# Softmax sums of a self-attention kept in four lanes of 32 rows, inverted there and spread by fp32r products

## The chip, the cores and the metric

The kernel runs on one core of one Trainium2 chip. The metric is the device time of one execution in microseconds (us), the median of three runs. TensorE is called PE below (PEld is its weight load), VectorE DVE, ScalarE ACT and GpSimd POOL.

## The reference

Four batch elements of 512 tokens with 160 channels pass through two blocks. The first is a cross-attention to 77 context rows with 20 heads of 8. The second is a transformer block with 20 heads of 64: a self-attention over the 512 tokens, a cross-attention to the context, and a gated feed-forward layer. The change lies in the self-attention alone:

```python
def _attention(x, ctx, wq, wk, wv, wo, bo):      # x = ctx = layer norm of the tokens
    q = (x @ wq).reshape(B, N, HEADS, DHEAD).transpose(0, 2, 1, 3)
    k = (ctx @ wk).reshape(B, M, HEADS, DHEAD).transpose(0, 2, 1, 3)
    v = (ctx @ wv).reshape(B, M, HEADS, DHEAD).transpose(0, 2, 1, 3)
    sim = jnp.einsum('bhid,bhjd->bhij', q, k) * SCALE
    attn = jax.nn.softmax(sim, axis=-1)
    out = jnp.einsum('bhij,bhjd->bhid', attn, v)
    out = out.transpose(0, 2, 1, 3).reshape(B, N, INNER)
    return out @ wo + bo
```

## The kernel before

Each engine has its own instruction stream, written by hand; semaphores tie them together (`need_at(signal, n)` waits). PSUM has eight banks of 128 x 512 numbers.

The self-attention runs over 40 **groups** g: element b = g // 10, pair of heads p = g % 10. Every engine's loop over g has two **halves**, and a half has a slot for other work, `fill(b, k)`, with k = 2p in the first half and k = 2p + 1 in the second. So an element has 20 halves, k = 0 to 19. On PE a half is: two score products for the row maxima (`leading_scores`, banks 0 and 1), eight pairs of score products with the keys on the rows (`key_scores`, banks 2 to 5), the projection of later keys (first half) or queries (second half, bank 7), the fill, half of the products with the values (`mix_values`, bank 6), and last `sum_keys` (first half) or `turn_max` (second half), both in bank 7. Products in fp32r are one instruction, products in fp32 are two (two passes), which is why counts in the trace double.

What the change touches:

- **Maxima.** DVE reduces the leading scores to `nmax` (L1260). `turn_max` (L1870) turns the four blocks of `nmax` into rows in bank 7, DVE copies them to `mrow` (L1266), and the fourth product of each `key_scores` group (L1862) subtracts them. PE starts the next group's first L1862 only when `mrow_ready` allows.
- **Sums.** POOL adds the exponentials over the key blocks into `ksum`. `sum_keys` (L1909) multiplies it with a 0/1 column, so that one row of bank 7 per head holds that head's 512 sums. DVE adds the bank to `sums` (L1284, L1287).
- **Inverse.** After seven pairs (`EARLY`) and after the tenth, `turn_sum_rows` (L1916) turns `sums` so that queries lie on the partitions, DVE inverts the few columns in use (`invert`, L1294), and `spread_inverse` (L1923) multiplies a broadcast column with the identity, so that a bank holds the inverse sums of a pair, 64 equal rows for each head. DVE multiplies the head outputs `attnT` with it (`scale_heads`, L1300).
- **Where in the element.** The early inverse is taken at k = 15 and spread at k = 16 to 19 (two pairs of heads in banks 2 and 3 a half, one at k = 19). The late one is taken at k = 1 of the next element and spread at k = 3 (two pairs) and k = 4 (one). At k = 2 and 3 DVE also takes the layer norm's statistics, and at k = 7 to 10 its columns.

PE's `emptied(b, k)` holds back the next `key_scores` until DVE and ACT have emptied banks 2 and 3 of what the fill of half k put there:

```python
for g in range(G + 4):
    b, p = divmod(g, PAIRS)
    row_max(g + 1, 2); row_max(g + 1, 3)
    key_rest(g + 2)
    fill(b, 2 * p)
    add_sums(g - 1)
    row_max(g + 2, 0); row_max(g + 2, 1)
    query_rest(g + 3)
    fill(b, 2 * p + 1)
    max_rows(g + 1)
```

This is DVE's loop (one statement a line in the kernel): what a fill adds at an odd k stands ahead of `max_rows`, the copy for which PE's next scores wait.

## Time and profile before

| | |
|---|---|
| median of 3 runs | 1252.99 us (1250.91 to 1253.5) |
| the profiled execution | 1252.52 us, of it span 1250.8 us |
| PE busy | 1160.8 us, 93% |
| DVE busy | 793.7 us, 63% |
| ACT, POOL busy | 496.1 and 495.9 us, 40% each |
| mean granted PE clock | 0.973 |

A share is that of the whole span, which has three stages: the first block until about 260 us, the self-attention until about 935 us, and the cross-attention and feed-forward part until the end. The numbers of a half are read from the timeline, where the start of a row to the start of the next is what an operation costs PE; the duration printed with a row also holds the end of its pipeline, which overlaps the next.

### The profile page before, as it was taken

Reading aid. Unit: us, or ns where it says so; the run is one execution under the profiler, and the core shown is the slowest. Engines: PE = TensorE matmul, PEld = TensorE weight load, DVE = VectorE, ACT = ScalarE, POOL = GpSimd, SP = SyncE. Lnnn points to the kernel's source line nnn. Section 1 sums busy time; section 2 is a strip of 40 time slices with the busy share of each in tenths; the row PEclk is TensorE's granted clock in tenths of the full one; section 3 lists DMA queues with packets and bytes.
Section 4 is the critical chain, followed back from the end, with each engine's and each line's share of the span. In section 5 each row is a group of like instructions: output and inputs, shape, how many; then the busy total and the mean of one; then the engine's idle time right before and its main releaser. Section 6 shows DMA issues by size and latency. Waiting matters only on the chain.

```text
span 1250.8 us, 19053 instructions
## 1 busy us (share of the span) xinstructions
PE 1160.8 (93%) x7508; PEld 729.3 (58%) x7508; DVE 793.7 (63%) x1543; ACT 496.1 (40%) x723; POOL 495.9 (40%) x288
## 2 busy tenths in 40 slices
PE   6789888889999999999999999999988999998898
PEld 5334443355556665556655566555565676776677
DVE  5454657676776566655667555675218877878584
ACT  2446454444444333443344432344224435343211
POOL 5425362408744444443445546444403333122000
PEclk9699898899999999999999999999998999999899
DMA  6010101000000000000000000002000000000001
GB/s 136 1 44 1 43 1 53 1 1 1 1 2 1 1 1 1 1 21 2 1 1 1 22 1 1 1 1 85 1 24 12 12 12 1 1 1 1 1 11 32
DMA packets 17718, 16.68 MB, mean 13 GB/s; under 512 B 4427, under 2 KB 15071, under 8 KB 17631
## 3 DMA queue, kind: packets, MB, share of 16 engines
q1 hardware_dynamic: 15200, 13.84, 4.1%
q10 hardware_dynamic: 2431, 1.63, 0.5%
q8 instruction: 61, 1.00, 0.3%
q14 instruction: 26, 0.21, 0.1%
HBM read 14.15 MB, written 1.31 MB: 12 GB/s over the span
## 4 chain that ended last, share of the span: by engine, by line
PE 80%; DVE 11%; issue 5%; ACT 3%; DMA 1%; POOL 0%; SPq 0%; POOLq 0%; DVEq 0%; ACTq 0%
PE scores L1898 10%; PE scores L1858 9%; PE scores L1492 5%; PE scores L1534 4%; PE scores L1840 4%; PE scores L2078 4%; PE scores L1931 4%; PE scores L1862 3%; PE scores L1923 3%; PE scores L1493 3%; PE scores L1494 3%; PE scores L1495 3%; PE scores L2156 3%; PE scores L2144 3%; PE scores L1909 3%
## 5 line engine op out<-in xcount | busy, mean ns | idle before, releaser
L1260 DVE TENSOR_REDUCE nmax<-scores 128x2 f32<-128x1024 f32 x160 | 195.2, 1220 | 57.0 <-PE scores L1840 56.8
L833 ACT ACTIVATE prob<-scores 128x1024 f32<-128x1024 f32 x108 | 105.7, 1026 | 169.0 <-PE scores L1862 169.0
L620 POOL TENSOR_TENSOR ksum<-prob 128x1024 f32<-128x1024 f32 x27 | 64.9, 2402 | 239.2 <-PE scores L1909 198.0
L672 ACT ACTIVATE attnT<-scores 13x512 f32<-13x512 f32 (+2 forms) x142 | 83.7, 589 | 186.1 <-PE scores L1898 91.7
L644 POOL TENSOR_TENSOR prob<-prob,inv 128x616 f32<-128x616 f32 x40 | 50.8, 1269 | 194.2 <-DVE inv L1409 194.2
L1898 PE MATMUL scores<-prob,vals 128*64 128x512 f32 x432 | 104.0, 602 | 0.0
L833 ACT ACTIVATE probT<-scores 128x1024 f32<-128x1024 f32 x52 | 51.0, 1026 | 84.5 <-PE scores L1862 84.5
L1840 PE MATMUL scores<-k_hi,q_hi 64*128 64x512 f32 x320 | 72.3, 446 | 2.2 <-DVE nmax L1260 1.2
L1858 PE MATMUL scores<-q_hi,k_hi 64*128 64x512 f32 x320 | 64.9, 399 | 7.4 <-issue 6.7
L620 POOL TENSOR_TENSOR ksum<-probT 128x1024 f32<-128x1024 f32 x13 | 31.3, 2406 | 93.9 <-PE scores L1909 93.9
L1862 PE MATMUL scores<-mrow,ones_r 64*128 64x512 f32 x320 | 65.2, 401 | 3.0 <-DVE mrow L1266 3.0
L624 POOL TENSOR_TENSOR ksum<-ksum,prob 128x1024 f32<-128x1024 f32 x27 | 64.3, 2383 | 5.0 <-ACT prob L833 3.0
L627 POOL TENSOR_TENSOR ksum<-ksum,prob 128x1024 f32<-128x1024 f32 x27 | 64.8, 2399 | 2.1
L672 ACT ACTIVATE heads_room<-scores 128x512 f32<-128x512 f32 x60 | 35.9, 598 | 75.0 <-PE scores L2156 48.9
L1858 PE MATMUL scores<-q_lo,k_hi 64*128 64x512 f32 x320 | 64.1, 393 | 0.0
L1858 PE MATMUL scores<-q_hi,k_lo 64*128 64x512 f32 x320 | 64.0, 393 | 0.0
L1023 DVE TENSOR_TENSOR probT<-scores,prob 73x512 f32<-73x512 f32 x60 | 40.9, 682 | 35.4 <-PE scores L1534 26.3
L1287 DVE TENSOR_TENSOR sums<-scores,sums 128x512 f32<-128x512 f32 x36 | 24.9, 692 | 57.2 <-PE scores L1909 57.2
L587 POOL TENSOR_TENSOR q_rn<-n2g,minus_half 128x20 f32<-128x20 f32 (+1 forms) x7 | 53.6, 7660 | 9.2 <-DVE n2g L1053 9.2
L1840 PEld LDWEIGHTS scores<-k_hi,q_hi 64*128 64x128 f32 x320 | 30.0, 184 | 46.7 <-issue 38.6
L1266 DVE CAST mrow<-scores 65x512 fp32r<-65x512 f32 x40 | 27.4, 685 | 45.8 <-PE scores L1870 45.5
L672 ACT ACTIVATE vals<-scores 128x512 f32<-128x512 f32 (+5 forms) x72 | 36.8, 511 | 41.6 <-PE scores L1814 15.2
(326 smaller groups left out, 2720.7 us busy)
## 6 DMA issues: line engine op xcount, KB each, us to landing
resid<-x ACTq DMA_DIRECT2D x4, 320.0 KB, 7.2
w2v<-L_xattn_a_wv SPq DMA_DIRECT2D x1, 1280.0 KB, 7.0
w2k<-L_xattn_a_wk SPq DMA_DIRECT2D x1, 1280.0 KB, 5.6
out<-attnT SPq DMA_DIRECT2D x4, 320.0 KB, 2.5
wo<-L_xattn_a_wo SPq DMA_DIRECT2D x1, 800.0 KB, 5.0
w2o<-L_xattn_a_wo SPq DMA_DIRECT2D x1, 800.0 KB, 7.2
w_room<-L_xattn_a_wq SPq DMA_DIRECT2D x2, 320.0 KB, 3.1
w_room<-L_xattn_a_wq SPq DMA_DIRECT2D x8, 80.0 KB, 3.0
```

Of the source, the lines that this page charges most:

```text
L587: nc.gpsimd.tensor_tensor(q_rn[:, lo:hi], n2g[:, lo:hi], minus_half[:, lo:hi], ALU.pow)\
L620: nc.gpsimd.tensor_tensor(total, a[:, 0:2 * BANK], a[:, 2 * BANK:4 * BANK], ALU.add)\
L624: nc.gpsimd.tensor_tensor(total, total, c[:, 0:2 * BANK], ALU.add).then_inc(ksum_step.up(), 1)
L627: nc.gpsimd.tensor_tensor(total, total, c[:, 2 * BANK:4 * BANK], ALU.add)\
L672: nc.scalar.activation(out, in_, ACT.Copy, scale=scale).then_inc(done.up(), 1)
L833: nc.scalar.activation(ring[(2 * g + c // 2) % 3][:, half:half + 2 * BANK], two, ACT.Exp)\
L1260: nc.vector.tensor_reduce(nmax[:, g % 2, i, 0:D1 + 1:D1], scores[:, 0:2, :], X, ALU.max, negate=True)\
L1492: mm(out, w[0][:, c], n_hi[:, n, :], start=True, stop=False)
L1840: last = mm(bank[h], q_hi[half, g % QK, i * P:(i + 1) * P], k_hi[half, g % QK, :], start=True, stop=True)
L1858: mm(out[h], k[half, g % QK, keys_c], q[half, g % QK, :], start=(n == 0), stop=False)
L1862: last = mm(out[h], ones_r[half, :], mrow[half, :], start=False, stop=True)
L1898: last = mm(bank[6][half, :], vals[:, c, (2 * p + h) * D1:(2 * p + h + 1) * D1], ring[(2 * g + c // 2) % 3][:, at:at + BANK], start=(c == ...
```

## The change

- `sum_keys` makes four products of 32 columns of the 0/1 matrix and 256 queries instead of two of 64 columns and 512 queries. Bank 7 then holds, in four lanes of 32 rows, first half of the queries for the first and the second head of the pair, then the second half. `add_sums` adds 256 columns instead of 512, with 1e-30 added on the first of a set.
- `turn_sum_rows` is gone. `invert` takes the reciprocal of all 128 x 256 of `sums` in place, rounds it to fp32r (`inv_hi`) and keeps the rest (`inv_lo`).
- `spread_inverse` multiplies a kept 0/1 matrix `take`, made once by ACT, with `inv_hi` and `inv_lo`, from the upper or lower 64 rows, each 256 columns wide: bank 2 gets the first half of the queries of two pairs, bank 3 the second half. `scale_heads` follows that layout.
- `turn_max` is a product in fp32r with an fp32r identity instead of an fp32 transposition; `nmax` is kept in fp32r with one more column.
- Since banks 2 and 3 are now both in use in k = 4 and 15, the first block's last projection moves from k = 4 and 13 to k = 13 and 14, and one value product of the next element from k = 19 to k = 15.

```diff
             def add_sums(g):
-                if g % PAIRS == 0:
-                    nc.vector.tensor_copy(sums[:, :], bank[7]).then_inc(sum_added.up(), 1)
+                if g % PAIRS in (0, EARLY):
+                    if g:
+                        need_at(inv_ready, 2 * (g // PAIRS) + (g % PAIRS == EARLY))
+                    nc.vector.tensor_scalar(sums[:, 0:BANK // 2], bank[7][:, 0:BANK // 2], 1e-30, None, ALU.add)\
+                        .then_inc(sum_added.up(), 1)
                 else:
                     need_at(sum_added, g)
-                    nc.vector.tensor_tensor(sums[:, :], bank[7], sums[:, :], ALU.add).then_inc(sum_added.up(), 1)
+                    nc.vector.tensor_tensor(sums[:, 0:BANK // 2], bank[7][:, 0:BANK // 2], sums[:, 0:BANK // 2], ALU.add)\
+                        .then_inc(sum_added.up(), 1)
-            def invert(b, late, one):
-                need_at(sum_tr, 2 * b + late + 1)
-                for half in range(2):
-                    last = nc.vector.reciprocal(rnat[:, :, half, lo:hi], turned[:, :, half, lo:hi])
-                last.then_inc(rnat_ready.up(), 1)
+            def invert(b, late):
+                nc.vector.reciprocal(half, half).then_inc(inv_step.up(), 1)
+                nc.vector.tensor_copy(inv_hi[:, :], half).then_inc(inv_step.up(), 1)
+                nc.vector.tensor_tensor(inv_lo[:, :], half, inv_hi[:, :].bitcast(F32), ALU.subtract)\
+                    .then_inc(inv_ready.up(), 1)
...
             def turn_max(g):
-                    last = nc.tensor.transpose(bank[7][0:D1 + 1, i * P:(i + 1) * P], nmax[:, g % 2, i, :], ident[:, :])
+                    last = mm(bank[7][0:D1 + 2, i * P:(i + 1) * P], nmax[:, g % 2, i, :], ident_r[:, :],
+                              start=True, stop=True)
...
             def sum_keys(g):
-                for h, half in enumerate(halves):
-                    last = mm(bank[7][half, :], one_col[:, D1 - 1 - p:2 * D1 - 1 - p], ksum[:, h, :],
-                              start=True, stop=True)
+                for n in range(2 * 2):
+                    part, h = divmod(n, 2)
+                    last = mm(bank[7][lane[n], 0:BANK // 2], one_col[:, D1 - 1 - p % EARLY:D1 - 1 - p % EARLY + LANE],
+                              ksum[:, h, part * BANK // 2:(part + 1) * BANK // 2], start=True, stop=True)
-            def spread_inverse(b, p, one):
-                need_at(rnat_ready, 2 * b + (1 if p < EARLY else 2))
-                for i in range(RT):
-                    for h, half in enumerate(halves):
-                        last = mm(one[half, i * P:(i + 1) * P], rnat[:, i, h, p:p + 1].broadcast_to([P, D1]),
-                                  ident[:, :], start=True, stop=True)
-                last.then_inc(rinv_tr.up(), 1)
+            def spread_inverse(b, p, n):
+                need_at(inv_ready, 2 * b + (1 if p < EARLY else 2))
+                for i in range(n):
+                    for part in (inv_hi, inv_lo):
+                        for q, half in enumerate(halves):
+                            last = mm(bank[2 + q][:, i * BANK // 2:(i + 1) * BANK // 2],
+                                      take[half, (p + i) % EARLY, :, :].rearrange("p h m -> p (h m)"), part[half, :],
+                                      start=(part is inv_hi), stop=(part is inv_lo))
+                    last.then_inc(rinv_tr.up(), 1)
```

PE's order in the first spreading half of element 0 (k = 16), from the last key projection to the next score product. Before:

```order
L1495 MATMUL scores<-n_tail,wk_tail 128x512
L1923 MATMUL scores<-ident,rnat 64x128 x16
L1898 MATMUL scores<-probT,vals 64x512 x4
L1909 MATMUL scores<-ksum,one_col 64x512 x2
L1840 MATMUL scores<-k_hi,q_hi 128x512 x2
```

Now, the same stretch of PE (`take` is the 0/1 matrix, and a row is one call here, so an fp32 call counts once):

```order
L1531 MATMUL scores<-n_tail,wk_tail 128x512
L1960 MATMUL scores<-inv_hi,take 128x256 x2
L1960 MATMUL scores<-inv_lo,take 128x256 x2
L1960 MATMUL scores<-inv_hi,take 128x256 x2
L1960 MATMUL scores<-inv_lo,take 128x256 x2
L1935 MATMUL scores<-probT,vals 64x512 x4
L1948 MATMUL scores<-ksum,one_col 32x256 x4
L1876 MATMUL scores<-k_hi,q_hi 128x512 x2
```

Sixteen fp32 products of 128 columns give way to eight fp32r products of 256, and the two sum products to four that are half as wide; nothing else has moved in this half.

DVE's order in element 0 from the second half of group 7 (k = 15) to the next half, before:

```order
L1248 SCALAR_TENSOR_TENSOR q_lo<-scores,q_hi 128x512
L1294 RECIPROCAL rnat<-scores 128x4x7 x2
L1266 CAST mrow<-scores 65x512
L1260 TENSOR_REDUCE nmax<-scores 128x2 x2
L1254 TENSOR_TENSOR k_lo<-scores,k_hi 128x512
L1300 TENSOR_TENSOR attnT<-scores,attnT 128x512 x2
```

DVE there now:

```order
L1272 SCALAR_TENSOR_TENSOR q_lo<-scores,q_hi 128x512
L1323 RECIPROCAL sums<-sums 128x256
L1325 CAST inv_hi<-sums 128x256
L1327 TENSOR_TENSOR inv_lo<-sums,inv_hi 128x256
L1290 CAST mrow<-scores 65x512
L1284 TENSOR_REDUCE nmax<-scores 128x2 x2
L1278 TENSOR_TENSOR k_lo<-scores,k_hi 128x512
L1336 TENSOR_TENSOR attnT<-scores,attnT 128x2x256 x2
```

Three wider operations stand where two narrow reciprocals stood, ahead of the `mrow` copy; the scaling keeps its place and its size.

## Rows read from the trace of the kernel before

**Rows 1.** The page: the chain that ended last, its share by engine.

```profile
PE 80%; DVE 11%; issue 5%; ACT 3%; DMA 1%; POOL 0%; SPq 0%; POOLq 0%; DVEq 0%; ACTq 0%
```

**Rows 2.** Busy time in one element of the self-attention (stretch, length, engines, PE clock).

```profile
400.00:562.00 162.00, 159.42 (x1042) 99.08 (x1044) 100.00 (x149) 63.16 (x83) 72.54 (x31) 1.00 0.02 5
```

**Rows 3.** Timeline of PE, element 0, k = 16 (start, duration, engine, line).

```profile
392.86 1.97 PE L1923 MATMUL scores<-ident,rnat 128*64 128x128 f32 x32
394.65 1.89 PE L1898 MATMUL scores<-probT,vals 128*64 128x512 f32 x8
396.37 1.03 PE L1909 MATMUL scores<-ksum,one_col 128*64 128x512 f32 x4
397.33 0.50 PE L1840 MATMUL scores<-k_hi,q_hi 64*128 64x512 f32 x2
397.67 0.39 PE L1858 MATMUL scores<-q_hi,k_hi 64*128 64x512 f32 x2
397.90 0.40 PE L1858 MATMUL scores<-q_hi,k_lo 64*128 64x512 f32 x2
```

**Rows 4.** Timeline of PE and DVE, element 0, k = 17 and 19.

```profile
402.36 1.36 DVE L1300 TENSOR_TENSOR attnT<-scores,attnT 128x512 f32<-128x512 f32 x2
402.81 1.89 PE L1898 MATMUL scores<-prob,vals 128*64 128x512 f32 x8
404.63 0.65 PE L1870 MATMUL scores<-ident,nmax 128*65 128x128 f32 x4
405.21 0.50 PE L1840 MATMUL scores<-k_hi,q_hi 64*128 64x512 f32 x2
405.32 0.69 DVE L1266 CAST mrow<-scores 65x512 fp32r<-65x512 f32 x1 [1.60 <-PE scores L1870]
...
418.04 1.09 PE L1923 MATMUL scores<-ident,rnat 128*64 128x128 f32 x16
418.97 1.46 PE L1898 MATMUL scores<-probT,vals 128*64 128x512 f32 x6
```

**Rows 5.** Timeline of the first block: four lanes of 32 columns, 512 columns wide.

```profile
68.79 0.62 PE L1547 MATMUL scores<-vals,one_col 128*32 128x512 f32 x2
69.25 0.60 PE L1547 MATMUL scores<-vals,one_col 128*32 128x512 f32 x2
```

**Rows 6.** Timeline of PE: fp32r value products of 256 columns, one after the other.

```profile
687.76 0.28 PE L1811 MATMUL scores<-wv_hi,n_hi 128*128 128x256 f32 x1
687.88 0.28 PE L1812 MATMUL scores<-wv_lo,n_hi 128*128 128x256 f32 x1
```

**Rows 7.** DVE groups by line and form (busy, mean ns).

```profile
L1409 DVE RECIPROCAL inv<-sum 128x8 f32<-128x8 f32 x40 | 8.1, 203 | 1.4
L1090 DVE RECIPROCAL inv<-sum 128x80 f32<-128x80 f32 x4 | 2.6, 653 | 0.1
L949 DVE TENSOR_TENSOR n_lo<-cols,n_hi 128x128 fp32r<-128x128 f32 x48 | 14.9, 310 | 1.6
```

**Rows 8.** Timeline of DVE, element 1, k = 3.

```profile
456.92 0.69 DVE L1266 CAST mrow<-scores 65x512 fp32r<-65x512 f32 x1
```

**Rows 9.** PE groups by line: the turned sums (busy, mean ns, idle before).

```profile
L1916 PE MATMUL scores<-ident,sums 128*128 128x128 f32 x32 | 4.8, 274 | 0.9 <-DVE sums L1287 0.9
```

**Rows 10.** Timeline of PE: fp32r products of 78 columns, four row lanes, weight loads.

```profile
204.03 0.42 PEld L1571 LDWEIGHTS scores<-krep,k_hi 32*128 32x128 f32 x12
204.37 0.20 PEld L1571 LDWEIGHTS scores<-krep,k_lo 32*128 32x128 f32 x4
```

**Rows 11.** Timeline of PE, element 1, k = 7: a wait at the layer norm's columns.

```profile
489.59 0.50 PE L1858 MATMUL scores<-q_hi,k_hi 64*128 64x512 f32 x2 [0.70 <-issue]
```

**Rows 12.** Timeline of DVE, element 3, k = 15.

```profile
866.37 1.23 DVE L1260 TENSOR_REDUCE nmax<-scores 128x2 f32<-128x1024 f32 x1 [0.69 <-PE scores L1840]
869.44 0.69 DVE L1266 CAST mrow<-scores 65x512 fp32r<-65x512 f32 x1 [1.42 <-PE scores L1870]
```

**Rows 13.** Timeline of DVE, element 0, k = 15.

```profile
389.24 0.69 DVE L1266 CAST mrow<-scores 65x512 fp32r<-65x512 f32 x1 [2.08 <-PE scores L1870]
```

More of the change, by code:

```diff
@@ L103, in build @@
         w2q = split_weight("w2q", INNER)
+        with ExitStack() as norm_time:
+            nrows = norm_time.enter_context(nc.sbuf_tensor("nrows", [P, 2, 2 * P], F32))
+            cols = norm_time.enter_context(nc.sbuf_tensor("cols", [P, 2, P], F32))
+        inv_hi = sb("inv_hi", [P, BANK // 2], F32R)
+        inv_lo = sb("inv_lo", [P, BANK // 2], F32R)
+        norm_rest = sb("norm_rest", [P, 2 * P])
+        with ExitStack() as first_time:
+            sx = first_time.enter_context(nc.sbuf_tensor("sx", [P, 2, RT * H, 1 + NIP], F32))
+            vip_mask = first_time.enter_context(nc.sbuf_tensor("vip_mask", [P, 2, H, NIP], F32))
+            vipT = first_time.enter_context(nc.sbuf_tensor("vipT", [P, 2, LANE + H * NIP], F32))
+        take = sb("take", [P, EARLY, 2, D1], F32R)
+        take_rest = sb("take_rest", [P, (2 * RT * H * (1 + NIP) + 2 * H * NIP + 2 * (LANE + H * NIP)) - EARLY * 2 * D1])
+        rows_of_heads = sb("rows_of_heads", [P, EARLY, 2])
         w0_room = sb("w0_room", [P, 4, ET, C])
@@ L842, in fill @@
                     turned_heads(B - 1, 1, bank[3])
+                if b == 0 and k == 15:
+                    act.wait_ge(a0n_ready.handle, B)
+                    act.wait_ge(vout_mm.handle, B)
+                    nc.scalar.activation(take[:, :, :, :], rows_of_heads[:, :, :].unsqueeze(3)
+                                         .broadcast_to([P, EARLY, 2, D1]), ACT.Copy).then_inc(take_ready.up(), 1)
                 if element(b) and 7 <= k <= 10:
@@ L852, in fill @@
                     value_copy(b + 1, 0, k - 13, bank[3])
-                if element(b + 1) and k == 19:
-                    value_copy(b + 1, 0, 3, bank[3])
+                if element(b + 1) and k == 15:
+                    value_copy(b + 1, 0, 3, bank[2])
             for g in range(G + 4):
@@ L1297, in scale_heads @@
-            def scale_heads(b, p, one):
-                need_at(rinv_tr, PAIRS * b + p + 1)
-                need_at(at_evac, PAIRS * b + p + 1)
-                nc.vector.tensor_tensor(attnT[:, p, :], one, attnT[:, p, :], ALU.mult).then_inc(at_scaled.up(), 1)
+                    nc.vector.tensor_tensor(sums[:, 0:BANK // 2], bank[7][:, 0:BANK // 2], sums[:, 0:BANK // 2], ALU.add)\
+                        .then_inc(sum_added.up(), 1)
+            def invert(b, late):
+                n = 2 * b + late
+                half = sums[:, 0:BANK // 2]
+                need_at(sum_added, PAIRS * b + (PAIRS if late else EARLY))
+                nc.vector.reciprocal(half, half).then_inc(inv_step.up(), 1)
+                need_at(inv_step, 2 * n + 1)
+                nc.vector.tensor_copy(inv_hi[:, :], half).then_inc(inv_step.up(), 1)
+                need_at(inv_step, 2 * n + 2)
+                nc.vector.tensor_tensor(inv_lo[:, :], half, inv_hi[:, :].bitcast(F32), ALU.subtract)\
+                    .then_inc(inv_ready.up(), 1)
@@ new lines, in scale_heads @@
+            def scale_heads(b, p, n):
+                need_at(rinv_tr, PAIRS * b + p + n)
+                need_at(at_evac, PAIRS * b + p + n)
+                for q in range(2):
+                    part = attnT[:, p:p + n, q * BANK // 2:(q + 1) * BANK // 2]
+                    last = nc.vector.tensor_tensor(part, bank[2 + q][:, 0:n * BANK // 2].rearrange("p (n q) -> p n q", n=n), part,
+                                                   ALU.mult)
+                last.then_inc(at_scaled.up(), 1)
```

86 lines of the change are left out of this document (36 added, 50 removed).

## The prediction

> **What bounds the kernel now.** I read the page first: PE holds 80% of the chain that ended last, DVE 11% [rows 1]. Then the busy time by stage, since a share over the span hides where the limit lies: in one element of the self-attention PE works 159 of 162 us at the full granted clock (1.00, so 2.4 GHz), DVE 100, POOL 73 and ACT 63 [rows 2]. So PE's instruction stream is the bound there, and a microsecond taken from it counts unless another engine is late at that place. Which places those are I read from the timeline, half by half: a row's start to the next row's start is PE's price, and the bracket behind a DVE row tells how long DVE had waited for PE.
>
> At k = 17 DVE waits 1.60 us before it may copy `mrow` [rows 4], at k = 15 2.08 us [rows 13]. At k = 3 there is no bracket: the copy at 456.92 follows DVE's scaling and statistics at once [rows 8]. At k = 7 and 9 PE itself waits for the layer norm's columns (0.70 us in the example) [rows 11]. Those are the places where a faster PE only waits longer.
>
> **The change, part by part.**
>
> *Sums, 40 times.* The old step costs 0.96 us (396.37 to 397.33) [rows 3]. Eight value products of 512 columns, two side by side, take 1.72 (394.65 to 396.37) [rows 3], 0.43 for each pass of 512 columns, so of the 0.96 two passes are 0.86 and 0.10 is the step to another division of the array: the value products take 1.82 up to `turn_max` [rows 4] but 1.72 up to `sum_keys`, which uses the same 64-column division. In the first block four lanes of 32 columns pass 512 columns in 0.46 (68.79 to 69.25) [rows 5], so four lanes do run together. New: two passes of 256 columns, 0.43 to 0.46, a step into the 32-column division, 0.10, and out of it, 0.10: 0.64. Gain 0.32 x 40 = **12.8 us**; 17 if the added step were free, 9 if it cost 0.20.
>
> The Trainium skill (TensorEngine Tiling (Array Packing), Key Properties) says that a change of tiling mode drains TensorE. This speaks against the change, which adds such a step to every sum and behind every spread; the row's 0.10 agrees that there is a price, a small one; at twice that the 64 added steps would take 6.4 us more from the gain.
>
> *Spreading, 16 times two pairs of heads.* Old: 1.79 (392.86 to 394.65) [rows 3]. New: four pairs of fp32r products of 256 columns, upper and lower rows side by side. Two such with 512 columns start 0.23 apart (397.67, 397.90) [rows 3], and whole-array products of 256 columns with a full weight load start 0.12 apart [rows 6]; so 4 x 0.12 = 0.48 and the added step to the value products' division, 0.10. Gain 1.79 - 0.58 = 1.21. The three at k = 3 of elements 1 to 3 gain next to nothing, since DVE had no idle time ahead of that copy [rows 8]; I leave them 0.1 each. 13 x 1.21 + 3 x 0.1 = **16.0 us**.
>
> *Spreading, 8 times one pair.* Old 0.93 (418.04 to 418.97) [rows 4], new 0.24 + 0.10; gain 0.59 x 8 = **4.7 us**.
>
> Does DVE keep up at k = 17? Its scaling ends at 403.72 (402.36 + 1.36) [rows 4] and depends on `q_lo` before it, not on the spread, which becomes shorter. PE would end `turn_max` 1.2 to 1.4 us earlier than 405.21, at about 403.9. So DVE's 1.60 us shrinks to 0.2, and no wait arises. Next late there is the scaling, whose result PE needs before the next `key_scores`: 0.1 us of room.
>
> *The turned sums, 8 times.* 4.8 us busy in all, 0.6 each, and 0.9 of waiting ahead of the last ones [rows 9]. Up to 0.2 of each 0.6 is the pipeline's end, beside which the next product already runs; so 0.4. For 7 of them 0.4 x 7 + 0.9 = **3.7 us**; the eighth is in the next item but one.
>
> *The inversion on DVE, 8 times.* The trace has no reciprocal of 256 a partition, but 8 take 203 ns and 80 take 653 [rows 7]: 6.25 ns for each more, so 653 + 176 x 6.25 = 1.75 us. A subtraction of 128 columns into fp32r takes 310 ns [rows 7]; 128 more at 1 ns each (`mrow`'s 512 take 0.69 [rows 4], so 0.38 for 384 more) make it 0.44, and the rounding no more. Together 2.6 us instead of 0.5, ahead of the `mrow` copy. At k = 15 of elements 0 to 2 DVE has 2.08 us of idle time there besides those 0.5 [rows 13], and PE gets a value product more (0.93, four steps of 0.23) less the turned sums: no wait, by about 0.5 us. The room at k = 1 is similar, with a projection beside it on PE. At k = 15 of element 3 there is no such cover: the last maximum ends at 867.60 [rows 12], the inversion at 870.2, `mrow` at 870.9 instead of 870.13 (869.44 + 0.69) [rows 12]. **Loss 0.7 us**, with the turned sums' gain inside.
>
> *Maxima in fp32r, 40 times.* Old 0.58 (404.63 to 405.21) [rows 4], two steps of division in it. No fp32r product of 128 columns is in the trace. From below: 256 columns at 0.12, so 0.06 each. From above: 78 columns in four lanes, twelve of them in 0.34 (204.03 to 204.37) [rows 10], three rounds of 0.113; if all of it is streaming, 128 columns take 0.186. So four cost 0.24 to 0.74 where now about 0.4 is spent between the steps: a gain of 0.2 or a loss of 0.3. The 256-column row is the nearer in form (whole array, one product after another), so I take a gain of 0.15, in 28 halves (not at k = 7 and 9 of four elements, k = 3 of three, and element 3's k = 15, where DVE decides): **4.2 us**.
>
> *The rest.* Moving the value product and the two projections adds no work. ACT's one `take` stands at k = 15 of element 0, with the value copies behind it; with 896 columns at the 1 ns each of DVE's copies it is an estimated 0.9 us, hidden by the value products and the 1.72 us of `mix_values` on PE, and without that cover it costs 0.9 once. Its waits, for the last element's first-block results, were met a half before. Two small DVE operations in the opening cost up to **0.3 us**. A narrower add shortens DVE by 40 x 0.27 us, off the path. POOL's sums and the DMA queues are untouched.
>
> **Sum.** 12.8 + 16.0 + 4.7 + 3.7 - 0.7 + 4.2 - 0.3 = 40.4 us. From the profiled execution's 1252.5 us this leaves 1212 us; the median of the runs is 0.5 us above that execution, no more than their spread.
>
> **The rivals.**
>
> 1. *DVE takes the place of PE in the spreading halves.* The room at k = 17, 19, 15 and 1 is only 0 to 0.5 us. If the scaling with its new layout or the inversion is a few tenths slower, each such half loses some of its gain. At a loss of 0.8 us in 16 halves (four an element): 1225 us. For it: the small rooms. Against: the operations read and write as many columns as before.
> 2. *The maxima are slower in fp32r*, at the upper bound of 0.186: loss of 0.3 instead of a gain of 0.15 in 28 halves, and up to 0.1 in others: 1225 us.
> 3. *Weight loads are not hidden in the spreads.* If the load for a row half waits for the product before it in the same rows, a pair costs a load beside its stream, 0.11 more (the load's own rounds of 0.113 [rows 10]): 4 x 0.11 x 13 + 2 x 0.11 x 8 = 7.5 us less, 1220 us. Against: [rows 6], where a full load and 256 columns fit in 0.12. The Trainium skill (TensorE: Matmul & The Clock Gate, The mechanism) states that a load overlaps products in flight only where the row group differs; by that rule this rival would hold, and the 0.12 of same-row products disagrees.
> 4. *The inversion decides.* It stands ahead of `mrow` in seven halves. It is slower than before from the point at which each one holds PE for 40 / 7 = 5.8 us beyond its room, so at 8.9 us instead of 2.6, 3.4 times what the two reciprocal rows give; at 10 us for each the kernel takes 1260 us. Against: 176 more elements would have to cost over six times as much each as the 72 between the two rows.
> 5. *Better than forecast*: free added steps and the lower bound of the maxima: 17 instead of 12.8, and 2.5 more: 1205 us, or less where a wait that I do not see goes too.
>
> **How the numbers follow.** The forecast (1206 to 1219) has 0.59, rival 1 0.16, rival 2 0.07, rival 3 0.05, rival 5 0.08, rival 4 0.03, and 0.02 are for no change. The range takes in rivals 1 to 3 with some more, and the low end: 1203 to 1228. All cases but the last two are faster by far more than 0.2%, about what a measurement can tell here: faster 0.95, same 0.02, slower 0.03.
>
> **What would show it.** Right: the sum products followed 0.6 to 0.7 us later by the next scores; the eight spreading products 0.5 us long; a reciprocal of 1.75 us; no PE wait at k = 16 to 19; DVE's bracket ahead of `mrow` near 0.2 at k = 17 and gone at k = 3; the waits at k = 7 and 9 longer by about what `turn_max` gains. Wrong: PE idle before L1862's successor or before the scores in the spreading halves (rival 1), a `turn_max` step over 0.6 (rival 2), pairs of spreads 0.2 apart (rival 3), or a fall of the granted clock below 1.00 where PE now waits.

## The result, and the profile after

The changed kernel takes 1220.2 us, the median of four runs (1216.03 to 1222.36), beside 1252.2 us (1250.91 to 1253.5) for the kernel before on the same chip: a ratio of 0.9739, 95% interval 0.9723 to 0.9754. The forecast was 1212 us, range 1203 to 1228. The profiled execution took 1220.49 us, 1218.8 of it span. So 32 us were gained where 40.4 were forecast, and the question is where the other 8 are.

The chain of the page first, to be read against [rows 1]:

```profile
PE 77%; DVE 13%; issue 5%; ACT 3%; DMA 0%; POOL 0%; SPq 0%; POOLq 0%; DVEq 0%; ACTq 0%
```

PE has lost share of the chain to DVE. The next row is the busy time in the same twenty halves as [rows 2], which are now 9 us shorter (stretch, length, then PE, PEld, DVE, ACT and POOL with their instructions, then PE's clock):

```profile
395.00:548.40 153.40, 149.55 (x960) 90.09 (x956) 102.63 (x153) 63.58 (x84) 73.08 (x32) 1.00 0.02 5
```

Before, PE was idle for 2.6 of 162 us; now for 3.85 of 153.4, with DVE busier than it was. The stage is still PE's, but no longer so purely.

**Steps that came as forecast.** Timeline of PE in the changed kernel: the step to the next scores behind `turn_max` and behind `sum_keys`, and the spreading at element 3's k = 17.

```profile
827.19 0.46 PE L1906 MATMUL scores<-ident_r,nmax 128*66 128x128 f32 x4
827.58 0.50 PE L1876 MATMUL scores<-k_hi,q_hi 64*128 64x512 f32 x2
...
831.30 1.94 PE L1935 MATMUL scores<-prob,vals 128*64 128x512 f32 x8
833.17 0.64 PE L1948 MATMUL scores<-ksum,one_col 128*32 128x256 f32 x8
833.74 0.49 PE L1876 MATMUL scores<-k_hi,q_hi 64*128 64x512 f32 x2
...
852.17 0.39 PE L1960 MATMUL scores<-inv_hi,take 64*128 64x256 f32 x2 [0.24 <-issue]
852.36 0.31 PE L1960 MATMUL scores<-inv_lo,take 64*128 64x256 f32 x2
852.48 0.31 PE L1960 MATMUL scores<-inv_hi,take 64*128 64x256 f32 x2
852.60 0.30 PE L1960 MATMUL scores<-inv_lo,take 64*128 64x256 f32 x2
852.83 1.94 PE L1935 MATMUL scores<-prob,vals 128*64 128x512 f32 x8
854.70 0.46 PE L1906 MATMUL scores<-ident_r,nmax 128*66 128x128 f32 x4
```

`turn_max` takes 0.39 (827.19 to 827.58) instead of 0.58 [rows 4]. The sums take 0.57 instead of 0.96 [rows 3], but the value products ahead now take 1.87 up to the sums (831.30 to 833.17) instead of 1.72 to 1.77 before: the step into the 32-column division. The spread takes 0.66 (852.17 to 852.83) instead of 1.79 [rows 3]; its first pair takes 0.19, the next two 0.12 each, and the last with the step out 0.23. The value products behind it take 1.87 (852.83 to 854.70), where behind the old spread they took 1.82 [rows 4].

**Element 3, k = 15.** Timeline of DVE and POOL, then of PE, in the changed kernel, where [rows 12] showed `mrow` copied at 869.44, 1.84 us behind the last maximum:

```profile
837.50 1.74 DVE L1323 RECIPROCAL sums<-sums 128x256 f32<-128x256 f32 x1
838.91 2.36 POOL L642 TENSOR_TENSOR ksum<-ksum,prob 128x1024 f32<-128x1024 f32 x1
839.28 2.14 DVE L1325 CAST inv_hi<-sums 128x256 fp32r<-128x256 f32 x1
841.45 0.42 DVE L1327 TENSOR_TENSOR inv_lo<-sums,inv_hi 128x256 fp32r<-128x256 f32 x1
841.80 0.68 DVE L1290 CAST mrow<-scores 65x512 fp32r<-65x512 f32 x1
842.53 0.80 PE L1898 MATMUL scores<-mrow,ones_r 64*128 64x512 f32 x2 [2.75 <-DVE mrow L1290]
843.12 0.63 PE L1894 MATMUL scores<-q_hi,k_hi 64*128 64x512 f32 x2
843.55 0.63 PE L1894 MATMUL scores<-q_hi,k_lo 64*128 64x512 f32 x2
...
846.24 3.06 PE L1935 MATMUL scores<-probT,vals 128*64 128x512 f32 x8
849.24 0.64 PE L1948 MATMUL scores<-ksum,one_col 128*32 128x256 f32 x8
```

The reciprocal took the forecast 1.74 us. The rounding behind it, on which the forecast spent 0.44 at most, took 2.14: it began at 839.28 while POOL's addition ran, and ended at 841.42, 0.15 after that addition's end (838.91 + 2.36 = 841.27). PE waited 2.75 us for `mrow`. Then products that start 0.23 apart elsewhere started 0.43 apart, and the eight value products took 3.00 us instead of 1.87. The granted clock of that stretch says why (columns as above, the clock third from the end):

```profile
842.50:849.00 6.50, 6.47 (x28) 3.69 (x28) 3.53 (x4) 2.05 (x2) 0.00 (x0) 0.53 0.00 0
849.00:853.00 4.00, 3.76 (x36) 2.31 (x36) 0.48 (x2) 1.96 (x2) 2.87 (x2) 1.00 0.00 0
```

For 6.5 us after the wait PE ran at about the lower of its two levels (0.53, near 1.2 of 2.4 GHz), then at the upper one again. The repeat of the changed kernel shows the same wait and the same stretch.

**The late inversion of element 2**, at k = 1 of element 3, has the same trouble in its subtraction. Timeline of the changed kernel:

```profile
735.85 1.59 POOL L565 TENSOR_TENSOR w2q_lo<-w_room,w2q_hi 128x640 fp32r<-128x640 f32 x1
736.08 1.65 DVE L1327 TENSOR_TENSOR inv_lo<-sums,inv_hi 128x256 fp32r<-128x256 f32 x1
738.02 0.50 PE L1894 MATMUL scores<-q_hi,k_hi 64*128 64x512 f32 x2 [1.27 <-DVE resid L1345]
```

The subtraction takes 0.42 in the rows above, but 1.65 here, until 737.73; POOL's operation, here a split of weights for the next block, ended at 737.44. PE waited 1.27 us.

**Half steps 7 and 9**, where PE's wait was to grow, as [rows 11] showed it with 0.70. Timeline of the changed kernel, element 1, k = 7:

```profile
473.98 2.36 POOL L642 TENSOR_TENSOR ksum<-ksum,prob 128x1024 f32<-128x1024 f32 x1
474.57 1.85 DVE L966 CAST n_hi<-cols 128x128 fp32r<-128x128 f32 x1
477.29 0.50 PE L1894 MATMUL scores<-q_hi,k_hi 64*128 64x512 f32 x2 [0.91 <-issue]
```

The wait is 0.91 us. The rounding of the columns (`n_hi`) takes 1.85 us and ends at 476.42, again just behind POOL's addition (476.34). The groups by line show that this is no rare row, and that the reciprocal is not touched by it (busy, mean ns of one):

```profile
L1323 DVE RECIPROCAL sums<-sums 128x256 f32<-128x256 f32 x8 | 13.9, 1744 | 0.0
L966 DVE CAST n_hi<-cols 128x128 fp32r<-128x128 f32 x48 | 24.1, 501 | 1.7
```

The mean of the 48 `n_hi` hides two prices: 0.23 us for most, 1.8 to 2.1 at k = 7 and 9. The kernel before has the same group with the same mean, 497 ns, so the evidence was there beforehand, in a row that the forecast did not use.

The Trainium skill (SBUF — State Buffer, Who interferes with whom) states that DVE and GpSimd share a pair of ports, which whoever issues first holds for a whole instruction: a DVE copy or cast in a two-port mode, and a DVE instruction with two SBUF inputs beside a GpSimd one that reads SBUF, block or are blocked; a DVE instruction with one SBUF input outside those modes isn't. The trace agrees: the cast (2.14) and the two-input subtraction (1.65) end just behind POOL's operation, and the reciprocal with its one input takes 1.74 us whatever POOL does. That the cast is in a two-port mode is not shown directly, but its rate fits: away from POOL it takes 0.23 us for 128 columns and 0.29 for 256, the two-operand instruction of experiment 2 0.29 and 0.43.

**Half by half.** Half steps are measured between like instructions, here and below from the first projection product of a half on PE to that of the next. So measured, the kernel gained 28.5 of its 32.0 us of span in the 78 half steps from the first projections of the self-attention (at 251 us before) to those in element 3's k = 14, 1.2 ahead of them (where executions differ by as much) and only 2.3 from there to the end. Element 3's sums of k = 14 and of k = 16 stand 16.07 us apart (833.17 to 849.24), before 12.65.

### The profile page after: what moved, and what is told of

Its sections match the earlier page's. It is cut to its first block, busy times and chain, and to the rows that moved or that the text cites. A ratio compares the mean times of both kernels' runs of the same rounds, so it can differ in the third digit from the quotient of the medians.

```text
span 1218.8 us, 18355 instructions
## 1 busy us (share of the span) xinstructions
PE 1121.5 (92%) x7156; PEld 695.1 (57%) x7156; DVE 806.9 (66%) x1561; ACT 496.5 (41%) x724; POOL 496.4 (41%) x288
## 4 chain that ended last, share of the span: by engine, by line
PE 77%; DVE 13%; issue 5%; ACT 3%; DMA 0%; POOL 0%; SPq 0%; POOLq 0%; DVEq 0%; ACTq 0%
PE scores L1935 10%; PE scores L1894 9%; PE scores L1528 5%; PE scores L1570 4%; PE scores L1876 4%; PE scores L2108 4%; PE scores L1898 3%; PE scores L1969 3%; PE scores L1530 3%; PE scores L1529 3%; PE scores L1531 3%; PE scores L2186 3%; PE scores L2174 3%; PE scores L2195 2%; PE scores L1948 2%
## 5 line engine op out<-in xcount | busy, mean ns | idle before, releaser
L1284 DVE TENSOR_REDUCE nmax<-scores 128x2 fp32r<-128x1024 f32 x160 | 195.5, 1222 | 63.8 <-PE scores L1876 63.6
L1935 PE MATMUL scores<-probT,vals 128*64 128x512 f32 x208 | 51.5, 617 | 0.0
L2174 PE MATMUL scores<-vals,heads_room 64*128 64x77 f32 x640 | 45.1, 280 | 5.5 <-DVE prob L1433 3.0
L1935 PEld LDWEIGHTS scores<-prob,vals 128*64 128x64 f32 x432 | 26.3, 136 | 41.4 <-issue 36.7
```

Source lines behind the costliest of these rows:

```text
L1284: nc.vector.tensor_reduce(nmax[:, g % 2, i, 0:D1 + 1:D1], scores[:, 0:2, :], X, ALU.max, negate=True)\
L1935: last = mm(bank[6][half, :], vals[:, c, (2 * p + h) * D1:(2 * p + h + 1) * D1], ring[(2 * g + c // 2) % 3][:, at:at + BANK], start=(c == ...
L2174: last = mm(bank[h][:, i * NT:(i + 1) * NT], qcol2[half, g % 2, i * P:(i + 1) * P], kT2[half, p, b * NT:(b + 1) * NT], start=True, stop=True)
```

## The experiments

Each ratio is to the kernel before on the same chip, with its 95% interval. All stand on the changed kernel, if not said otherwise. The kernel before took 1251.7 to 1253.0 us on the chips used, so the times of two runs can be set beside each other to about 1 us. The diffs show the lines that matter and leave out others, such as the raising of semaphores.

**The changed kernel again.**

> The changed kernel itself, so that the others of this set stand beside it on one chip. Every theory: 1216 to 1222 us, 0.974 of before.

Measured: 1220.79 us, 0.9749 [0.9736, 0.9763]. This is the base of the runs below.

**1. Another instruction for the rounding.** My first theory was that the form of the copy makes it wait for POOL.

```diff
-nc.vector.tensor_copy(inv_hi[:, :], half)
+nc.vector.scalar_tensor_tensor(inv_hi[:, :], half, 1.0, half, ALU.mult, ALU.max)
```

> Edit: inv_hi is rounded by a two-operand operation (max of the inverse with itself) instead of a copy; same result. Theory A (DVE's fp32 copy from SBUF to SBUF has to wait until POOL's running addition ends, and that wait is what holds mrow at element 3, k = 15): inv_hi takes about 0.42 us in all eight places instead of 0.29 to 2.14, PE's wait for mrow there falls from 2.75 us to about 1.0, the granted clock stays at 1.00 behind it, and the kernel takes 4 us less than the changed one, about 1216. Rival B (the 1.74 us reciprocal is what is too long there, the rounding's wait is hidden): the wait stays above 2 us, the time within 1 us of the changed kernel.

Measured: 1219.77 us, 0.9738 [0.9723, 0.9754]: no change. Timeline of this run, element 3, k = 15:

```profile
836.69 2.35 POOL L642 TENSOR_TENSOR ksum<-ksum,prob 128x1024 f32<-128x1024 f32 x1
837.08 2.24 DVE L1325 SCALAR_TENSOR_TENSOR inv_hi<-sums 128x256 fp32r<-128x256 f32 x1
840.44 0.50 PE L1898 MATMUL scores<-mrow,ones_r 64*128 64x512 f32 x2 [2.85 <-DVE mrow L1290]
```

The new instruction also ends just behind POOL's addition (839.04) and takes 2.24 us; PE waits 2.85. My theory fell in this form, and the numbers are those of rival B, but not for its reason: the rounding's wait is not hidden. The new instruction reads its one operand twice from SBUF, and by the rule of the Trainium skill quoted above that is the other way of meeting POOL, so the exchange could not have helped.

**2. The same in all roundings**, the layer norm's included, in the changed kernel and in the kernel before (`n_tail` is rounded in the same way).

```diff
-nc.vector.tensor_copy(n_hi[:, n, rows], to[:, 0, :])
+nc.vector.scalar_tensor_tensor(n_hi[:, n, rows], to[:, 0, :], 1.0, to[:, 0, :], ALU.mult, ALU.max)
```

> Edit: as the run with inv_hi, and the layer norm's n_hi and n_tail are rounded in the same way. Theory A: n_hi takes about 0.3 us everywhere instead of 1.8 to 2.0 in the eight places at k = 7 and 9, PE's waits of 0.64 to 1.6 us there go, and the kernel takes 7 to 10 us less than with inv_hi alone, about 1208. Rival B: these places wait for the chain of five operations as such; 2 us less at most.

> Edit: the kernel before, with the layer norm's n_hi and n_tail rounded by the two-operand operation; nothing of the change. Theory A (the copy waits for POOL): n_hi 0.3 us everywhere, PE's waits at k = 7 and 9 gone, 6 to 9 us less than before, ratio 0.993 to 0.995. Rival B: ratio 0.999 to 1.001.

Measured: 1224.16 us, 0.978 [0.9767, 0.9793], and on the kernel before 1255.37 us, 1.0028 [1.0018, 1.0038]. Both are 0.3% slower, the first in part by the clock (last section). The roundings still took 1.9 to 2.1 us at k = 7 and 9, the instruction is a few hundredths longer, and PE's waits there grew to about 1.06 and 0.84 us. Both expectations missed, for the same reason.

**3. The reciprocal earlier.** In element 3 it comes ahead of the second `row_max`, in DVE's idle time; the exchanged roundings of 2 stay.

```diff
 row_max(g + 2, 0)
+if g == G - PAIRS + EARLY:
+    need_at(sum_added, g)
+    nc.vector.reciprocal(sums[:, 0:BANK // 2], sums[:, 0:BANK // 2])
 row_max(g + 2, 1)
```

> Edit: as the run with all rounded by the two-operand operation, and in element 3 the early reciprocal stands ahead of the half's second row maximum, where DVE was idle for 0.86 us. If the rest of PE's wait for mrow there (about 1.0 us) comes from the reciprocal's length: the wait falls to 0.5 or less and the kernel takes 0.5 to 1 us less than that run. Rival (the later row maximum then holds the next leading scores as long): no change.

Measured: 1227.59 us, 0.9787 [0.9764, 0.9811]; no gain over the 1224.16 of 2 can be told. The six executions lie apart, two at 1220.3 and 1221.0 (mean granted clock 0.971), four at 1227.5 to 1228.8 (0.964 or 0.965), and the profiled one is of the four. Its timeline, element 3, k = 15:

```profile
841.25 0.95 DVE L1329 SCALAR_TENSOR_TENSOR inv_hi<-sums 128x256 fp32r<-128x256 f32 x1
842.00 2.42 POOL L642 TENSOR_TENSOR ksum<-ksum,prob 128x1024 f32<-128x1024 f32 x1
842.23 2.47 DVE L1331 TENSOR_TENSOR inv_lo<-sums,inv_hi 128x256 fp32r<-128x256 f32 x1
```

The rounding now meets the end of one of POOL's operations (0.95 us), and the subtraction behind it meets the next one whole: 2.47 us, until 844.70, with POOL done at 844.42. PE's wait was to fall to 0.5 us or less and is 2.48. Here an earlier start only chose which of the chain's instructions met POOL.

**4. POOL's additions in halves of 512 columns.** If DVE waits for the operation that runs, it waits half as long. All three additions of a group are cut so.

```diff
-nc.gpsimd.tensor_tensor(total, total, c[:, 0:2 * BANK], ALU.add)
+nc.gpsimd.tensor_tensor(total[:, 0:BANK], total[:, 0:BANK], c[:, 0:BANK], ALU.add)
+nc.gpsimd.tensor_tensor(total[:, BANK:], total[:, BANK:], c[:, BANK:2 * BANK], ALU.add)
```

> Edit: the changed kernel with each of POOL's three additions of 1024 columns cut in two of 512; DVE is not touched. Theory A (a copy waits for the POOL operation that is running): inv_hi and n_hi wait at most 1.3 us instead of up to 2.1, since a running operation now lasts about 1.2; the kernel takes 3 to 6 us less than the changed one. Rival C (the copy is slow there for itself, whatever POOL runs): n_hi stays at 1.8 and the time within 1 us, or rises.

Measured: 1227.31 us, 0.9805 [0.9793, 0.9818]. The single rounding did become shorter: `n_hi` at k = 7 took 1.03 us instead of 1.85, and element 3's `inv_hi` 1.3 instead of 2.14. So what DVE waits for is POOL's running operation, and its length counts. But the instructions behind it then met the next operation: PE's wait at k = 7 went from 0.91 to 1.18, and at element 3's k = 15 it was 2.88. In this execution the clock also fell at k = 7 of elements 0 and 1 and at k = 9 of element 3 (0.86 to 0.87 over the half). The wait was not shortened in this way; what PE waits for must not stand behind such an instruction.

**5. Two terms of the forecast by themselves.** First the maxima in fp32 again.

```diff
-last = mm(bank[7][0:D1 + 2, i * P:(i + 1) * P], nmax[:, g % 2, i, :], ident_r[:, :], start=True, stop=True)
+last = nc.tensor.transpose(bank[7][0:D1 + 2, i * P:(i + 1) * P], nmax[:, g % 2, i, :].bitcast(F32), ident[:, :])
```

> Edit: turn_max turned back to an fp32 transposition, all else as changed. If the maxima's gain is PE time on the path (0.39 instead of 0.58 us a step, in 28 to 30 halves), the kernel takes 5 to 6 us more than the changed one, about 1226. Rival (DVE's mrow copy decides in most second halves, so the faster turn is hidden): within 2 us of the changed one.

Measured: 1224.27 us, 0.978 [0.9767, 0.9794], 3.5 us (1224.27 - 1220.79) slower than the changed kernel. Timeline of PE in this run, a `turn_max` and what follows it:

```profile
831.01 0.63 PE L1906 MATMUL scores<-ident,nmax 128*66 128x128 f32 x4
831.57 0.50 PE L1876 MATMUL scores<-k_hi,q_hi 64*128 64x512 f32 x2
```

The step is 0.56 again instead of 0.39. Set against the repeat of the changed kernel, 19 second halves are 0.16 to 0.19 longer and three (k = 15 of elements 0 to 2) 0.06 to 0.09, together 3.5 us. Not longer are the twelve that the forecast left out, but neither are k = 1 of elements 1 to 3, k = 3 and 11 of element 0 and the very first half, so its 28 halves were too many; the 3.5 lie between what I expected and the rival's 2. Besides, the clock moved both ways by as much: in this execution it did not fall at element 3's k = 15, where the sums of k = 14 and k = 16 stand 13.55 us apart instead of 16.00, but k = 9 and 10 of element 2 took 0.5 us more and the stretch behind the last sums 349.5 instead of 347.6.

Then the sums without their step to another division of the array: two products of 64 columns over the first 256 queries. It leaves out the second half of the queries and the sums by heads.

```diff
-for n in range(2 * 2):
-    part, h = divmod(n, 2)
-    last = mm(bank[7][lane[n], 0:BANK // 2], one_col[:, ...], ksum[:, h, part * BANK // 2:...])
+for h, half in enumerate(halves):
+    last = mm(bank[7][half, 0:BANK // 2], ones[:, 0:D1], ksum[:, h, 0:BANK // 2], start=True, stop=True)
```

> Edit: sum_keys as two products of 64 columns of ones and the first 256 queries instead of four of 32 columns. It leaves out the second half of the queries and adds every head into one sum, so its output is not the reference's. Streaming is the same (two passes of 256 columns), only the step into the 32-column division goes. If that step costs 0.10 us and is why a sum came out at 0.67 rather than the halved 0.53: 0.10 x 40 = 4 us less than the changed kernel. Rival (the four lanes as such are slower, or the step is free): either the step from the value products to the next scores falls by 0.2 and more, or not at all and the time stays within 1 us.

Measured: 1213.58 us, 0.9688 [0.9671, 0.9705]. Timeline of PE in this run, value products, sums, next scores:

```profile
826.15 1.94 PE L1935 MATMUL scores<-prob,vals 128*64 128x512 f32 x8
827.92 0.60 PE L1947 MATMUL scores<-ksum,ones 128*64 128x256 f32 x4
828.45 0.49 PE L1876 MATMUL scores<-k_hi,q_hi 64*128 64x512 f32 x2
```

The value products take 1.77 up to the sums instead of 1.87, the sums 0.53 instead of 0.57: 0.14 a sum, 5.6 us for forty, of the 7.2 by which the run is faster than the changed kernel. (In this execution element 2's k = 9 was also 0.9 us shorter: its clock did not fall, 1.00 instead of 0.84; nor did it fall at element 3's k = 15, which gave 2.6 us; the stretch behind the last sums was 2.0 longer.) Of the 0.14, 0.10 lie ahead of the sums and are the step into the 32-column division, as forecast. The other 0.04 lie in the sums. The run takes away the four lanes together with the step, so it does not tell whether the lanes or the step out of them cost these.

**6. The rounding later.** What was learnt in 1 to 4 leaves one way: do the rounding and the subtraction where POOL is done and nothing waits for DVE. Only the reciprocal stays ahead of the `mrow` copy; the other two come behind the next group's first `row_max`. First at element 3's k = 15 alone, then in all eight inversions.

```diff
 row_max(g + 1, 2)
+for late in (0, 1):
+    at = g - 1 - (0 if late else EARLY)
+    if at % PAIRS == 0 and element(at // PAIRS - late) and put_off(at // PAIRS - late, late):
+        round_inverse(at // PAIRS - late, late)
 row_max(g + 1, 3)
```

> One inversion is cut in two: in element 3's half step 15 only the reciprocal (1.74 us) stays ahead of the copy to mrow, and the rounding and the subtraction come behind the next row_max, by when GpSimd's additions have ended. All is computed as in the changed kernel. Theory A (what the prediction lacked is the 2.56 us of rounding and subtraction at this one place, 2.14 of it a wait for GpSimd, and the lower clock that followed it): TensorE's wait for mrow falls from 2.75 us to at most 0.4, the granted clock of the stretch behind it stays 1.00, the half step falls from 8.91 to about 6, and the kernel takes 1215 to 1216 us against 1220.5. Rival B (the chain only moves: the spreading products of half step 16 or the third leading scores now wait for the same rounding): the half steps 15 and 16 together stay within 0.5 us of what they were, 1220 us. Rival C (the clock falls there for another reason, and keeps falling without the wait): the wait goes, but the products stay 0.43 us apart; 1218 us.

Measured: 1217.14 us, 0.9717 [0.9703, 0.973]. Timeline of this run, and PE's clock in the stretch behind:

```profile
837.13 1.74 DVE L1323 RECIPROCAL sums<-sums 128x256 f32<-128x256 f32 x1
838.53 2.40 POOL L642 TENSOR_TENSOR ksum<-ksum,prob 128x1024 f32<-128x1024 f32 x1
838.79 0.62 DVE L1290 CAST mrow<-scores 65x512 fp32r<-65x512 f32 x1
839.47 0.50 PE L1911 MATMUL scores<-mrow,ones_r 64*128 64x512 f32 x2
840.46 0.62 DVE L1334 CAST inv_hi<-sums 128x256 fp32r<-128x256 f32 x1
841.11 0.43 DVE L1336 TENSOR_TENSOR inv_lo<-sums,inv_hi 128x256 fp32r<-128x256 f32 x1
841.69 0.39 PE L1973 MATMUL scores<-inv_hi,take 64*128 64x256 f32 x2 [0.57 <-DVE inv_lo L1336]
844.22 0.64 PE L1961 MATMUL scores<-ksum,one_col 128*32 128x256 f32 x8
```

```profile
839.40:844.00 4.60, 3.97 (x29) 2.09 (x28) 4.43 (x7) 1.94 (x2) 1.53 (x1) 1.00 0.00 0
```

`mrow` is copied at once behind the reciprocal, PE's bracket of 2.75 us is gone, the rounding still meets the end of POOL's addition (840.93) but takes only 0.62, the subtraction 0.43, the clock stays at 1.00, and the sums of k = 14 and k = 16 stand 11.42 us apart (832.80 to 844.22) instead of 16.07. That is 4.65 us, theory A of the expectation, and it has two parts. In experiments 1 to 5 the wait was there too (2.48 to 2.88 us in the six runs on the changed kernel): in four of these executions the clock did not fall behind it and the distance was 13.4 to 13.7, in two it fell and the distance was 14.95 and 15.8. So the wait costs some 2.2 us, and the fall of the clock, where it comes, another 1.3 to 2.4; of rival B only 0.57 us is seen, ahead of the first spread (841.69), and no run bears out rival C. The total moved by 3 to 4 us: besides, in this execution the clock fell at k = 9 of element 3 (0.88, and 9.72 us instead of 8.81, then 7.81 instead of 7.29), and did not fall at k = 9 of element 2 (1.00, and 9.74 us instead of 10.62).

> The same cut in all eight inversions; nothing is left out. Theory A: besides what the cut in element 3's half step 15 gives, the wait of 1.27 us in its half step 1, where the subtraction took 1.65 us beside GpSimd, goes too; the other six were hidden. 1214 to 1215 us. Rival B (as before, the later rounding delays the spreading or the sums): 1219 to 1222 us, with new waits of TensorE for inv_lo at half steps 3 and 16 or for sums at half step 16.

Measured: 1213.76 us, 0.9686 [0.9673, 0.97]. Element 3's k = 1 fell from 9.44 to 7.91 us; the k = 1 of elements 1 and 2 from 8.27 to 7.91, which I had called hidden, and k = 15 of elements 0 to 2 by 0.09 each. Together the roundings' place cost 4.65 + 1.53 + 0.71 + 0.27 = 7.2 us, and the kernel is 7.0 faster than in its own repeat (1220.79). Of it 6.3 us are what the forecast lacked at these places (4.25 + 1.46 + 0.56, see the section on the prediction); by the rest these halves are now better than forecast.

Timeline of the second run, element 3, k = 1:

```profile
736.66 0.74 DVE L1334 CAST inv_hi<-sums 128x256 fp32r<-128x256 f32 x1
737.33 1.56 POOL L569 TENSOR_TENSOR w2q_tail<-w2q_tail,w_room 128x640 fp32r<-128x640 f32 x1
737.44 1.73 DVE L1336 TENSOR_TENSOR inv_lo<-sums,inv_hi 128x256 fp32r<-128x256 f32 x1
```

The subtraction there still waits for POOL (1.73 us), and the half step is as short (7.91) as in elements 1 and 2, where the two operations took 0.28 and 0.42 or 0.43. So what paid is the place behind the `mrow` copy; whether POOL was idle there did not matter.

**7. The columns later too.** The same at k = 7 and 9 with the layer norm: only the two writes of `cols` stay ahead of `mrow`, PE waits for these alone, and the rounding, its rests and the next normalised rows follow the next `row_max`.

```diff
-if norm and 7 <= k <= 10:
+if norm and k in (7, 9):
+    put_columns(l, k - 7, bank[3])            # writes cols, raises cols_done
+if norm and k in (8, 10):
     norm_columns(l, k - 7, bank[3])
...
 row_max(g + 1, 2)
+if element(b) and p in (4, 5):
+    split_columns(b + 1, 2 * p - 8)           # n_hi, n_lo, n_tail
+    norm_rows(b + 1, 2 * p - 7)
```

> As the run with all eight inversions cut, and in half steps 7 and 9 the same with the layer norm's columns: only the two writes of cols stay ahead of the copy to mrow, TensorE waits for these alone before it uses the bank again, and the rounding (1.85 to 2.04 us beside GpSimd), its rests and the next normalised rows come behind the next row_max. Nothing is left out. Theory A: TensorE's 0.91 us at each of these eight half steps goes, and with it the longer half step 9 of element 2; 1206 to 1209 us, which would be faster than both kernels. Rival B (the rounding is due soon after: the next turn of normalised rows, the third leading scores or the next projection then wait for it): the wait moves and the time is that of the run with the inversions alone, about 1214 us.

Measured: 1200.03 us (1199.56 to 1201.3), 0.9581 [0.9568, 0.9594]: faster than both kernels, and below the range that I expected. Timeline of DVE in this run, element 1, k = 7 and 8, and the group of all its roundings:

```profile
472.34 0.69 DVE L1307 CAST mrow<-scores 65x512 fp32r<-65x512 f32 x1 [1.44 <-PE scores L1941]
474.08 0.21 DVE L970 CAST n_hi<-cols 128x128 fp32r<-128x128 f32 x1
```

```profile
L970 DVE CAST n_hi<-cols 128x128 fp32r<-128x128 f32 x48 | 10.8, 225 | 1.4
```

DVE waits 1.44 us for PE ahead of `mrow` where PE had waited 0.91 for DVE, and the rounding takes 0.21. The half steps 7 and 9 fell from 8.81 to 7.15 us, by 1.66, not by 0.91: a second wait of 0.23 for `mrow` stood behind the first, and the remaining 0.5 I did not split. Element 2's k = 9, 10.89 in the second run of 6, is 7.15 too. Of the 15.7 us gained in the half steps against that run, some 2 are lost behind them, where the mean granted clock over the last 198 us is 0.96 against 0.98 (last section).

**8. The same columns in the kernel before.** Diff as in 7, without 6.

> The kernel before with the layer norm's columns put off in the same way in half steps 7 and 9, its inversions as they were; nothing is left out. Theory A (the wait of the roundings for GpSimd was in the kernel before the change and has nothing to do with it): half steps 7 and 9 fall from 8.81 us to about 7.4, which is what the half steps 11 and 17 beside them with as many products take, and element 2's half step 9 from 10.86 to the same; eight times 1.4 and 2 more is 13 us: 1239 to 1241 us, a ratio of 0.990. Rival B (the putting off pays only where the sums and maxima are short, as TensorE is otherwise the later one): 1247 us or more.

Measured: 1238.25 us, 0.9898 [0.9881, 0.9914]. Half steps 7 and 9 fell from 8.81 to 7.34, element 2's k = 9 from 10.86 to 7.34. So the place of the columns' rounding ahead of the copy is no part of the change; it cost 13 us in the kernel before already, unseen by me when I listed k = 7 and 9 as places where PE waits. The runs of 7 and 8 move the whole chain behind the two writes of `cols`, so they do not tell how much of this is the wait for POOL.

## Why the prediction was right, and where it missed

The time lay in the range, 8 us above the forecast. That it did is in part luck: the range reached up to 1228 for rivals 1 to 3, and most of what filled it, 6.3 us, came from a wait and a fall of the clock that had no term in the sum. Point by point, the mean of the like half steps before and after:

| term | forecast | measured |
|---|---|---|
| sums, each | 0.32 | 0.28 |
| spread of two pairs, k = 16 to 18 | 1.21 | 1.08 |
| the same at k = 3 | 0.1 | 0.35 |
| spread of one pair | 0.59 | 0.43 to 0.45 |
| maxima, where PE decides | 0.15 | 0.19 |
| inversion at element 3: from the sums of k = 14 to those of k = 16 | 11.82 left | 16.07 left |
| k = 1 of element 3 | 7.98 left | 9.44 left |
| k = 1 of elements 1 and 2 | 7.99 left | 8.27 left |

(The lengths "left" are the old 12.65, 8.53 and 8.54 with the forecast's terms: + 0.7 - 1.21 - 0.32 for the first, - 0.4 - 0.15 for the others.)

- **The inversion** is the step that failed: "the rounding no more" than the subtraction's 0.44, and with it the "Loss 0.7 us". The reciprocal, which I had to extend from two rows far off, came within 0.01 us; the rounding, which I took for the safe part, took 2.14 us beside POOL. At element 3's k = 15, where I had seen that there is no cover, PE waited 2.75 us and then ran 6.5 us at the lower clock: 4.25 us beyond the forecast, some 1.9 of it from the wait (13.7 in the like run 2 without the fall, 11.82 forecast) and 2.4 from the clock. A fall of the clock where PE now waits was on my list of signs that the forecast is wrong, but had no price in it. "The room at k = 1 is similar" failed as well: 1.46 us at element 3 and 0.28 each at two others. The two runs of 6 show both: with the rounding and the subtraction behind the `mrow` copy both losses go. That the rounding's excess is a wait for POOL they do not show; that rests on where the rows end and on experiment 4.
- **Sums and spreads**: the mechanism was right and the sizes were a little off. The step into the 32-column division costs 0.10 as forecast, but the sums behind it take 0.57 where the forecast left 0.54 (0.64 less the 0.10 ahead) and the run without the four lanes has 0.53; with 0.28 gained instead of 0.32 this is 1.6 us over forty sums. In the spreads I had priced the step out (0.11) but not the one in: their first pair takes 0.19 where the next takes 0.12, which is 0.07 of the 0.13 by which each double spread missed. [Rows 3] already had the same step in (397.33 to 397.67 is 0.34, the next two 0.23 apart). Another 0.05 is in the value products behind, 1.87 instead of 1.82: the old spread left PE in their division, the new one does not. Over thirteen double and eight single spreads: 2.9 us. No run takes the spreads back; their gain is read from the timeline alone.
- **Maxima**: near the 256-column row, as chosen, and a little better: 0.19 in place of 0.15. But by the run without it this came in 19 halves in full and not in 28: 0.8 us more there, 0.5 less in three others (k = 3 and 11 of element 0, the very first), and what k = 1 lacks is counted with the inversions.
- **k = 3** gained 0.35 where I had left 0.1; PE waits 0.65 us for `mrow` there, so DVE does decide, but it also got its sums and their idle time earlier.
- **k = 7 and 9** were right as far as they went: the wait grew from 0.70 to 0.91, by what `turn_max` gained. **k = 16 to 19** showed no wait of PE for DVE apart from element 3's; rival 1's mechanism came, but at k = 15 and k = 1, not in the spreading halves. Rivals 2 and 3 fell: a step of 0.39, pairs 0.12 apart. So did rival 4, as an inversion takes 4.3 us at most (1.74 + 2.14 + 0.42) and not 8.9, and rival 5.

In sum: 4.25 + 1.46 + 0.56 for the inversions, 1.6 for the sums and 2.9 for the spreads are 10.8 us short, 0.3 for the maxima and 0.75 (three times 0.25 at k = 3) are over. The 9.7 that this leaves are 1.5 more than the 8.2 missed: the stretch ahead of the self-attention was 1.2 shorter in the profiled execution after, and k = 9 of element 2 was 0.2 shorter.

## What to carry to other kernels

Before a DVE operation between SBUF tensors is priced by the mean of its group, split the group by what GpSimd does at that moment: two prices in one group (0.23 and 1.85 us) were the sign here that it waits for a running operation. Where such an operation stands ahead of something that the bounding engine needs, neither another instruction nor a shorter one on GpSimd helped; putting it off behind the urgent copy, where nothing waits for it, was worth 7 us for the inversions and 13 for the columns, also where it still met GpSimd. And a new wait of the bounding engine has a second price beside its length, as its clock may fall behind it: at element 3's k = 15 the wait cost 2.2 us without the fall, up to 4.6 with it.

## What I had not expected

- PE's granted clock falls behind some waits and not behind others, and their length alone doesn't tell which. In the changed kernel it was 0.53 for 6.5 us behind a wait of 2.75 us, and 0.64 for 4.6 us behind 1.83 us at element 2's k = 9, but not behind 0.91 and 1.11 us in other halves. In four other executions it did not fall behind the same 2.5 to 2.9 us; in the first run of 6 it did not behind 1.84 us at element 2's k = 9, but did (0.69 for 5.5 us) behind 0.92 us at element 3's k = 9. So the places move from kernel to kernel, and this alone makes differences of one to three microseconds: the changed kernel's runs of 2 and 3 are slower than it partly because it fell at element 0's k = 7 in them (0.89 and 0.88 over that half, 1.00 in the changed kernel). What sets it off stays open.
- Behind the last sums the executions differ as well. In the profiled ones of experiments 2 (changed kernel), 3, 5 (both), 6 (first) and 7 the clock over the last 198 us is 0.96 and the stretch takes 348.1 to 351.7 us, in the others of the changed kernel and its edits it is 0.98 and 346.0 to 347.6 us. The edits of 5, and that of 7 set against the second run of 6, leave the work there as it was. So a difference of 2 to 4 us between two runs says little of what an edit costs; that is read half step by half step.
- A wait of PE of 0.91 us, taken away, gave 1.66 us.
